# Multiplying the first two of sixteen weight steps from plain float32 operands, with the ScalarE, GpSimd and VectorE orders rearranged around it

### What is the reference?

```python
def layer0(x, weight, scale_log, codebook, lora_A, lora_B):
    lora_delta = lora_B @ lora_A * 0.5
    scale = exp(scale_log)
    wg = (weight + lora_delta).reshape(O, I // GROUP, GROUP)
    normalized = wg / scale
    idx = searchsorted(thresholds, normalized, side='left')   # 8 codebook entries
    w = (cb[idx] - normalized) + normalized
    return x @ ((w * scale).reshape(O, I) + lora_delta).T

def layer1(x, adapter_indices, W, lora_A, lora_B):
    return x @ W + (x @ lora_A[adapter_indices]) @ lora_B[adapter_indices]

x = x + layer0(x, ...)      # x: 8 x 256 x 1024, all matrices 1024 x 1024
x = x + layer1(x, ...)
```

### What does the change do?

Steps 0 and 1 are multiplied from the plain float32 tile `quan` and the plain float32 rows of W1 in `stage`, one matmul in place of three; the low-rank sums of these steps come from a plain float32 copy of A1. Their `high_weff` and `low_weff` are gone. W1 rows 0 to 3 are still split, but after rows 4 to 7, since pass 1 needs them at step 4; rows 4 and 5 are loaded before A1. ScalarE's list is rewritten: `copy_delta` comes before the masks, steps 5 and 6 are normalised by GpSimd, and the first two `take_m` stand before `high_weff(4, 0)`. VectorE's list has `weigh` in other places in steps 1 to 4, and all four dequantisations of steps 1 to 3 stand one or two places earlier. In the handover VectorE makes the low parts bank 0, 2, 1, 3, forms t4 ahead of t3, and makes t3's low part ahead of `low_p`; TensorE runs `product_7` ahead of the low-rank products.

```diff
+        WHOLE = 2
+        SPLITS = [B0[0], A0[0], B0[1], B0[2], A0[1], W[4], W[5], W[6], A1, W[7], W[0], W[1], W[2], W[3]]
-        NORM_BY_A = (4, 5, 6, 9, 13, 15)
+        NORM_BY_A = (4, 9, 13, 15)
...
 gpsimd:
-            low(W[0])
-            low(W[1])
             weigh(2)
             normalise(2)
             diag(2)
             diag(3)
-            low_weff(0)
             low(A0[1])
...
+            low(W[0])
             low_weff(2)
+            normalise(5)
+            low(W[1])
+            low(W[2])
             low_weff(3)
+            normalise(6)
+            low(W[3])
...
 scalar:
             masks(0, range(0, 1))
             copy_delta(1)
+            masks(0, range(1, NM))
+            copy_delta(2)
+            high(A0[1])
+            masks(1, range(NM))
+            copy_delta(3)
+            masks(2, range(0, 2))
+            high(W[4])
+            high(W[5])
+            stage_wait(act, A1)
+            a.activation(a1_whole[:].rearrange("p t (b r) -> p t b r", b=NB), staged(A1), ACT.Copy).then_inc(a1_turned, 1)
+            masks(2, range(2, NM))
...
+            masks(5, range(NM))
+            copy_delta(7)
+            take_m(0, 0)
+            take_m(0, 1)
+            high_weff(4, 0)
+            take_m(0, 2)
+            take_m(0, 3)
+            masks(6, range(0, 2))
+            high_weff(4, 1)
...
 vector:
+            for k in (1, 2, 3):
+                if k == 1:
+                    count(k, 5)
+                    weigh(3)
+                else:
+                    weigh(k + 2)
+                    count(k, 5)
+                count(k, 6)
+                count(k + 1, 0)
+                minus_norm(k)
+                count(k + 1, 1)
+                plus_norm(k)
+                dequantise(k, 0)
+                dequantise(k, 1)
+                count(k + 1, 2)
+                dequantise(k, 2)
+                count(k + 1, 3)
+                dequantise(k, 3)
+                count(k + 1, 4)
...
-            for bank in range(4):
+            for bank in (0, 2, 1, 3):
                 low_bank(bank)
...
 tensor:
+            def whole(k, t):
+                weff_wait(pe, k, t)
+                pe.wait_ge(diag_added, k * OP + t + 1)
+                for i, h in [(i, h) for i in range(QI) for h in range(2)]:
+                    last = t_.matmul(acc[2 * i + h][:], quan[:, k, block_of(t, i)],
+                                     stage[:, slot(W[k * OP + t]), h * HB:(h + 1) * HB], start=k == 0 and t == 0,
+                                     stop=False)
+                if t == OP - 1:
+                    last.then_inc(whole_mm, 1)
+            def whole_u(k):
+                pe.wait_ge(a1_turned, 1)
+                for t in range(OP):
+                    last = t_.matmul(ps_u[:, 0:QC], a1_whole[:, k * OP + t, :], quan[:, k, row_tile(t)],
+                                     start=k == 0 and t == 0, stop=False)
+                last.then_inc(weff_used, 1)
...
-            accumulate_by_parts(0)
+            whole(0, 0)
+            whole(0, 1)
             high_wait(pe, A0[1])
             low_wait(pe, A0[1])
             delta_product(4)
+            whole_u(0)
+            whole(1, 0)
             delta_product(5)
+            whole(1, 1)
+            whole_u(1)
+            high_by_high(2)
+            high_by_low(2, 0)
+            high_by_low(2, 1)
+            delta_product(6)
+            low_by_high(2)
...
             product_6(0)
+            pe.wait_ge(t_whole_v, 3 * QI)
+            pe.wait_ge(t3_hi_made, 2)
+            pe.wait_ge(t3_lo_made, 1)
+            product_7(0)
             pe.wait_ge(p_lo_ready, 2)
             pe.wait_ge(b_lo_ready, 1)
             add_lora(BANK_A[:], 0, 0).then_inc(c11_mm, 1)
```

More of the change, by code:

```diff
@@ L64, in two_layers @@
         b22_raw = sb(raws, "b22_raw", [P, KT, HB], f32)
-        sb(raws, "below_ut", [P, DT, NB * R1], f32)
+        a1_whole = sb(raws, "a1_whole", [P, DT, NB * R1], f32)
         ut = sb(raws, "ut", [P, D], f32)
@@ L190, in two_layers @@
         weff_used = sem("weff_used")
+        whole_mm = sem("whole_mm")
+        a1_turned = sem("a1_turned")
         m_acc = sem("m_acc")
@@ L258, in two_layers @@
         SLOT = {"b0": 0, "a0": 1, "a1": 2, "w": 3}
-        SPLITS = [B0[0], A0[0], B0[1], B0[2], W[0], W[1], A0[1], A1, W[2], W[3], W[4], W[5], W[6], W[7]]
-        BY_POOL = [B0[1], B0[2], W[0], W[1], A0[1], W[2], W[3], A1, W[4], W[5], W[6], W[7]]
+        WHOLE = 2
+        SPLITS = [B0[0], A0[0], B0[1], B0[2], A0[1], W[4], W[5], W[6], A1, W[7], W[0], W[1], W[2], W[3]]
+        BY_POOL = [B0[1], B0[2], A0[1], W[4], W[5], W[6], A1, W[7], W[0], W[1], W[2], W[3]]
         BY_VECTOR = [B0[0], A0[0]]
@@ L368, in weff_hi_wait @@
         def weff_hi_wait(eng, k, t=OP - 1):
-            eng.wait_ge(weff_hi_ready, OP * k + t + 1)
+            eng.wait_ge(weff_hi_ready, OP * (k - WHOLE) + t + 1)
         def weff_lo_wait(eng, k):
-            eng.wait_ge(weff_lo_ready, OP * (k + 1))
+            eng.wait_ge(weff_lo_ready, OP * (k - WHOLE + 1))
         def first(b, n=1):
@@ L427, in _ @@
             load_w(3)
+            load_w(4)
+            load_w(5)
             sp.wait_ge(ids_in, 16)
@@ L430, in _ @@
                 load_a1(b)
-            for t in range(4, DT):
+            for t in range(6, DT):
                 load_w(t)
@@ L552, in low_weff @@
             def low_weff(k):
-                if k >= 3:
+                if k >= 3 + WHOLE:
                     weff_used_wait(pool, k - 3)
@@ L597, in _ @@
             diag(3)
-            low_weff(0)
             low(A0[1])
-            normalise(3)
             diag(4)
             diag(5)
[L603 to L606, removed]
+            low(W[4])
+            normalise(3)
+            low(W[5])
             diag(6)
             diag(7)
-            low(W[4])
-            low(W[5])
+            low(W[6])
+            low(A1)
+            low(W[7])
+            low(W[0])
             low_weff(2)
-            low(W[6])
-            low(W[7])
+            normalise(5)
+            low(W[1])
+            low(W[2])
             low_weff(3)
+            normalise(6)
+            low(W[3])
             add_eye(5)
@@ L685, in high_weff @@
             def high_weff(k, t):
-                if k >= 3 and t == 0:
+                if k >= 3 + WHOLE and t == 0:
                     weff_used_wait(act, k - 3)
@@ L696, in take_m @@
                 act.wait_ge(m_acc, 4 * q + bank + 1)
+                if q == 0:
+                    low_wait(act, A1)
                 half = ((b11_raw, b12_raw) if q < 2 else (b21_raw, b22_raw))[bank % 2]
@@ L735, in _ @@
             copy_delta(1)
-            masks(0, range(1, 4))
+            masks(0, range(1, NM))
[9 more added lines that the diff above has]
+            masks(2, range(2, NM))
+            copy_delta(4)
@@ L737, in _ @@
+            high(W[6])
+            high(A1)
+            masks(3, range(0, 3))
+            high(W[7])
+            masks(3, range(3, NM))
+            copy_delta(5)
             high(W[0])
-            masks(0, range(4, NM))
-            copy_delta(2)
-            masks(1, range(0, 2))
+            high_weff(2, 0)
             high(W[1])
[L742 to L759, removed]
+            high_weff(2, 1)
             normalise(4)
             masks(4, range(0, 2))
-            high_weff(2, 0)
-            high_weff(2, 1)
+            high(W[2])
+            copy_delta(6)
@@ L764, in _ @@
             masks(4, range(2, NM))
-            for piece in (W[6], W[7]):
-                high(piece)
+            high_weff(3, 0)
+            high(W[3])
+            high_weff(3, 1)
+            masks(5, range(NM))
             copy_delta(7)
[L768 to L772, removed]
+            take_m(0, 0)
+            take_m(0, 1)
+            high_weff(4, 0)
+            take_m(0, 2)
@@ L773, in _ @@
+            take_m(0, 3)
+            masks(6, range(0, 2))
+            high_weff(4, 1)
             copy_delta(8)
-            normalise(6)
-            masks(6, range(0, 2))
-            for m in range(6, STEPS):
+            masks(6, range(2, 5))
+            take_ut(0)
+            masks(6, range(5, NM))
+            for m in range(7, STEPS):
                 ended = m // NJ - 1 if m % NJ == 2 else None
@@ L785, in _ @@
                         take_m(ended, bank)
-                if m >= 7 and m + 2 < STEPS:
+                if m + 2 < STEPS:
                     copy_delta(m + 2)
-                if m > 6 and m in NORM_BY_A:
+                if m in NORM_BY_A:
                     normalise(m)
@@ L889, in _ @@
             high_b(0)
-            act.wait_ge(t_whole_v, 2)
+            act.wait_ge(t_whole_v, QI)
             high_block(t2_hi, t2_raw, ROWS3, t2_hi_made)
-            act.wait_ge(t_whole_v, 4)
+            act.wait_ge(t_whole_v, 2 * QI)
+            high_block(t4_hi, t4_raw, ROWS3, t4_hi_made)
+            act.wait_ge(t_whole_v, 3 * QI)
             high_block(t3_hi, t3_raw, ROWS3, t3_hi_made)
             high_p(0)
```

(89 more changed lines are left out.)

### Where does the old version spend its time?

The page is one execution under the profiler, slowest core; times in us unless marked ns, Lnnn a source line. Parts: engine busy times, 40 slices in busy tenths (PEclk is TensorE's granted clock), DMA queues, the critical chain, the costliest instruction groups (busy, mean ns, idle before and its releaser), DMA issues.

```text
span 313.5 us, 4603 instructions
## 1 busy us (share of the span) xinstructions
PE 292.9 (93%) x1412; PEld 246.4 (79%) x1412; DVE 251.2 (80%) x419; ACT 176.4 (56%) x297; POOL 114.5 (37%) x105
## 2 busy tenths in 40 slices
PE   1395989999999999999999999999999999999996
PEld 1283878788788878888888888888888888888885
DVE  6899999999999999999996946928838649559341
ACT  3898999999999698586143413413505323234100
POOL 0899989899899957332000000000000000000000
PEclk9999899999999999999999999999999999999999
DMA  6964210110114000053037091380450640821202
GB/s 189 371 224 158 69 35 9 62 33 33 35 36 168 0 2 0 0 166 104 0 85 254 1 311 24 86 249 0 140 195 0 206 129 0 293 42 53 83 33 101
DMA packets 13475, 31.17 MB, mean 99 GB/s; under 512 B 2322, under 2 KB 7954, under 8 KB 12434
## 3 DMA queue, kind: packets, MB, share of 16 engines
q1 hardware_dynamic: 13458, 30.98, 31.1%
HBM read 22.58 MB, written 8.39 MB: 99 GB/s over the span
## 4 chain that ended last, share of the span: by engine, by line
PE 79%; DVE 10%; ACT 6%; issue 4%; DMA 1%; SPq 0%; DVEq 0%; ACTq 0%
PE acc L1374 13%; PE acc L1495 11%; PE acc L1494 11%; PE acc L1493 11%; PE acc L1382 6%; DVE q_ps L1022 6%; PE q_ps L1493 5%; PE q_ps L1494 5%; PE q_ps L1495 5%; PE ps_u L1480 5%; ACT mask L682 3%; PE acc L1499 2%; ACT b_raw L698 1%; PE ps_d L1341 1%; DVE q_ps L1017 1%
## 5 line engine op out<-in xcount | busy, mean ns | idle before, releaser
L1022 DVE SCALAR_TENSOR_TENSOR q_ps<-mask,dcb,q_ps 128x512 f32<-128x512 uint8 x96 | 71.6, 745 | 3.7 <-ACT mask L682 1.9
L682 ACT ACTIVATE mask<-norm,negbrk 128x512 uint8<-128x512 f32 x96 | 62.5, 719 | 1.3 <-DVE norm L995 1.1
L1374 PE MATMUL acc<-w_hi,weff_hi 128*128 128x512 f32 x96 | 37.6, 392 | 0.4 <-ACT b_raw L698 0.4
L1374 PE MATMUL acc<-w_lo,weff_hi 128*128 128x512 f32 x96 | 37.5, 391 | 0.0
L1382 PE MATMUL acc<-w_hi,weff_lo 128*128 128x512 f32 x128 | 32.1, 392 | 0.6 <-POOL weff_lo L557 0.6
L857 ACT ACTIVATE p_hl<-ps_u 128x256 fp32r<-128x256 f32 x8 | 3.1, 382 | 44.2 <-PE ps_u L1480 44.2
L1382 PEld LDWEIGHTS acc<-w_hi,weff_lo 128*128 128x128 f32 x128 | 23.2, 188 | 5.3 <-POOL weff_lo L557 1.1
L823 ACT ACTIVATE s_hi<-s_whole 128x1024 fp32r<-128x1024 f32 x8 | 8.5, 1063 | 32.5 <-DVE s_whole L1139 32.5
L557 POOL TENSOR_TENSOR weff_lo<-quan,weff_hi 128x256 fp32r<-128x256 f32 x32 | 24.1, 769 | 7.2 <-ACT weff_hi L691 7.1
L1341 PE MATMUL ps_d<-a_hi,b_hl 128*128 128x256 f32 x32 | 10.4, 343 | 15.7 <-DVE a_lo L929 6.0
L1493 PE MATMUL acc<-t_hi,s_hi 128*128 128x512 f32 x64 | 24.9, 389 | 0.0
(11 more groups left out here) (181 smaller groups left out, 818.5 us busy)
## 6 DMA issues: line engine op xcount, KB each, us to landing
x_raw<-xT SPq DMA_DIRECT2D x8, 1024.0 KB, 5.8
y_out<-y SPq DMA_DIRECT2D x14, 512.0 KB, 2.9
stage<-w SPq DMA_DIRECT2D x8, 512.0 KB, 5.7
b_raw<-lora_b SPq DMA_DIRECT2D x64, 64.0 KB, 3.5
wraw<-weight SPq DMA_DIRECT2D x14, 256.0 KB, 3.0
y_out<-y SPq DMA_DIRECT2D x3, 256.0 KB, 2.0
stage<-weight SPq DMA_DIRECT2D x2, 256.0 KB, 5.9
stage<-lora_a SPq DMA_DIRECT2D x8, 64.0 KB, 2.7
```

The source lines that it names most:

```text
L682: a.activation(mask[:, k % 2, i, :], norm[:, k % NN, :], ACT.Sign, bias=negbrk[:, i + 1:i + 2]).then_inc(mask_ready, 1)
L1022: v.scalar_tensor_tensor(out=bank, in0=mask[:, k % 2, n - 1, :], scalar=dcb[:, n:n + 1], in1=bank, op0=ALU.mult, op1=ALU.add).then_inc(sel ...
L1374: t_.matmul(acc[2 * i + h][:], weff_hi[:, k % 3, t, i * P:(i + 1) * P], w[:, j * OP + t, h * HB:(h + 1) * HB], start=j == 0 and n == 0 and ...
```

### How fast was the old version?

| | us |
|---|---|
| time, median of 3 runs (315.39 to 315.94) | 315.54 |
| the profiled execution's own time | 315.28 |
| its span | 313.5 |
| TensorE matmul busy | 292.9 (93%) |
| VectorE busy | 251.2 (80%) |
| ScalarE busy | 176.4 (56%) |
| GpSimd busy | 114.5 (37%) |

### What was predicted before the run?

TensorE was taken to bound the kernel from step 4 on. From 315.5 us, 3.7 came off for its earlier start of step 4 and 0.5 was given back in steps 5 and 6: 312.3 us, range 311.0 to 314.3.

### Faster or slower?

Slower: a run takes 0.51% more time than it did.

The changed kernel takes 317.25 us (median of 5 runs, 316.96 to 317.38) against 315.54 us before: 0.5% slower, ratio 1.0051 with a 95% interval of 1.0040 to 1.0062. The profiled execution took 317.32 us with a span of 315.5 us, against 313.5 us.

The account below looks back on a forecast made before the run.

Parts of the forecast that it names:

- TensorE's early start of step 4: Steps 0 to 4 on TensorE: step 4 was to start near 52.0 us instead of 55.69, 3.7 us sooner.
- The danger that a plain float32 product is too dear: Steps 0 and 1 on TensorE: 1.25 us or more per plain matmul, against an estimated 0.92, would bring the slow side.
- VectorE's tile 0.8 us sooner: Step 4's first tile on VectorE: earlier masks save 0.8 us of short idle times, tile at 51.3, high part 51.7.
- The start of step 4 taken as the measure of all work done: TensorE at step 4: its start, 3.7 us sooner, was booked in full as gain in the sum.
- What moves its start of step 4 moves the end: TensorE from step 4 on: the chain of waits stays on it, so 3.7 us sooner there reaches the end.
- 0.5 us given back: Steps 5 and 6: VectorE takes 6.95 us each against TensorE's 6.7, now without its lead, so 0.5 us is lost.
- The handover's new order gives nothing, or meets a wait: Handover: no TensorE wait before, so the new order gains nothing, or meets a wait that the earlier start would bring.
- The rival named: Plain matmul 1.25 us or more, step 4 near 55.9 us, handover waits: 316.5 us; chance of slower 0.08.

### Why was the prediction wrong?

**Cause of the outcome.** The change is 1.7 us slower (317.25 against 315.54) for two separate reasons. The new handover order costs 0.9 us, since it delays VectorE: alone on the kernel before, it took 316.50 us against 315.61. The early steps, from which 3.2 us were expected, cost 0.7 us: with the handover of before put back the changed kernel took 316.32 us against 315.61. TensorE did start step 4 2.74 us sooner, but lost 3.3 us in the next two steps. The largest part of that is a wait of 1.2 us for ScalarE's copy of the low-rank sum, which stands behind masks: with this one copy moved ahead, the changed kernel took 316.01 us instead of 317.25.

**TensorE's early start of step 4 (predicted 3.7 us, measured 2.74): right in kind.** TensorE was done with step 3 near 51.9 us, and the high part of step 4's tile came at 52.44 to 52.86, right behind the tile. So step 4 started at 52.95 us, where 52.0 was predicted and 55.69 was the start before. The danger that a plain float32 product is too dear (1.25 us or more) did not come true: eight of them took 6.87 us, 0.86 us each, where one split product takes 0.23 us. That is 3.7 times, and near the four passes that the Trainium skill states in "FP8 and Floating Point Precision", section "TensorE Precision Notes".

**VectorE's tile 0.8 us sooner: wrong.** The first tile of step 4 was complete at 52.40 instead of 52.10 us, 1.1 us later than predicted, and TensorE's start of the step came 0.95 us later than predicted. The one wait of 0.48 us that VectorE had from 16 to 57 us did go, but its work from one step to the next grew: its first mask sum of steps 3 and 4 began at 40.00 and 47.55 us before, at 39.97 and 47.85 us after, 7.88 us instead of 7.55. The new order puts two mask sums that need each other back to back (1.52 us for the two, where one alone takes 0.66), and the first dequantisation right behind the sum that it needs. The order is still of use: with VectorE's old order, the low-rank copy and delta products moved ahead and the handover of before, TensorE started step 3 at 47.30 us instead of 44.72, and the kernel took 317.76 us (316.03 and 316.08 in the two runs at full clock) where with the new order it took 314.82.

**The start of step 4 taken as the measure of all work done: wrong.** Before, the delta products of steps 8 and 9 were finished when step 4 began; after, both were still to come. Four matmuls of 0.12 us make one delta, so 0.94 us of the 2.74 us was only postponed.

**"What moves its start of step 4 moves the end", with 0.5 us given back: this is the step that failed in the early part.** The chain of waits stayed on TensorE from step 4 in the kernel before, and the prediction took this to mean that nothing else stood close behind. Three waits came up: 1.2 us at 57.8 to 59.0 us, where ScalarE's list holds the copy of the low-rank sum behind masks of step 6 (the copy began at 58.52 us); 0.5 us near 55.4 us and 0.5 us near 64.5 us for the second high parts of steps 4 and 5. With the postponed 0.94 us this makes 3.2 of the 3.3 us lost from the start of step 4 to that of step 6, where the changed kernel is 0.59 us behind. Moving the one copy ahead by some masks brought 316.01 us. The delta products issued one place earlier besides brought 315.56 us; the wait near 64.5 us went, the one near 55.4 us did not. In the kernel before, the copy ended at 59.41 us and TensorE's low-rank products began at 59.55, so this chain had no slack at all; in the changed kernel the copy ended 0.5 us sooner, and step 5 started just 0.53 us sooner. The prediction set the tile alone against TensorE's start. A smaller part, 0.3 us, was lost between step 8 and step 15; TensorE's one reported wait there was 0.44 us for GpSimd.

**The cap behind it.** With those two repairs TensorE led by 1.53 us at step 6 and by 0.80 us behind step 7, since ScalarE, which got VectorE's tile of step 6 at 66.18 us as late as before (66.13) and then had work without a pause until 79.64 us, could not copy the banks sooner. So even the repaired early part is worth about 0.8 us (314.82 us against 315.58, with the handover of before), not 3.2.

**"The handover's new order gives nothing, or meets a wait": this is the step that failed in the late part.** The prediction put its price at nothing because TensorE never waited there, and expected a wait only from an earlier start. VectorE was the engine to look at: it had nearly no idle time from 136 to 165 us, and its y sum was done at 159.18 us, 0.7 us ahead of the product that waits for it, which started at 159.91. The new order forms t3 after t2's low part, so ScalarE starts t3's second high part at 147.28 us, where it had both t2's and t3's done by 143.4 before; VectorE idles 0.60 us, and the sum begins at 160.72 in the changed kernel, 2.2 us later than before: 1.06 us is the later entry, 0.60 the idle time, and the remaining 0.6 us is spread over VectorE's block differences and low parts, which take longer in the new order. TensorE waits, and loses 0.94 us more up to the second batch's low-rank products.

**The rival named.** The way to the slow side was expected through a float32 price of 1.25 us or more, with step 4 no sooner than before and waits in the handover. The time came out 0.8 us above that rival's 316.5 us, but the price was 0.86 us and step 4 did start sooner; only the wait in the handover was there. That the time came near it is luck.

### What carries over to other kernels?

Before an engine's earlier start is booked as a gain, take the next instructions that it needs from the other engines and write the slack beside each: here the tile had 3.6 us, the copy of the low-rank sum none, and the smallest one decides. Compare two schedules by work done and not by the start of a stage, for postponed work comes back. An engine that no one waits for can be the one to reorder with the most care, if it has no idle time: its order sets how far its results stay ahead of those who need them.

### What was not expected of the hardware?

A float32 product of 128x128 by 512 columns shows as two matmul records and takes 0.86 us in a row of eight (6.87 us), against 3 x 0.23 = 0.69 us for the three split products; one unsplit step costs TensorE 6.87 - 5.5 = 1.4 us more, and its low-rank sums 0.86 us (27.06 to 27.92) instead of 0.7. While they ran, from 19.32 to 36.3 us, the granted clock stayed at full speed (2.4 GHz); before, TensorE had a wait of 3.24 us that ended at 30.52 us, and the mean granted clock from 32 to 36 us was 0.72, part of that stretch at the lower level of 1.2 GHz. Of VectorE, two mask sums of which the second needs the first took 1.52 us in a row, where they take 0.66 us each with another instruction between them.
